# Weights of a recurrent block loaded in smaller and later pieces, with fewer filler matmuls at both ends

## What was changed

The first weights come as four transfers of about 64 KB, two on each of two queues, and the first block of x is third on ScalarE's queue. The feed-forward weights and the third and fourth parts of x are no longer issued together but after the 4th, 11th and 19th tanh of the chain; x comes in five parts instead of four. The fillers ahead of the first product are four of 496 columns and one of 128 instead of six of 496, those of the tail (before the last block's transposition) four instead of eight. The biases of the first 40 columns are read as broadcasts of a column rather than from tiles that GpSimd fills, and ScalarE loads its table by an instruction of its own rather than by a first tanh.

```diff
--- before.py
+++ after.py
@@ -34,9 +34,9 @@
 RSQRT_MAGIC = 0x5F3759DF - 0x40000000 - 0x00400000
 NEWTON = 3
 X_EARLY = 8
-X_CHUNKS = [(0, BLK), (BLK, 2 * BLK), (2 * BLK, X_EARLY * BLK),
+X_CHUNKS = [(0, BLK), (BLK, 2 * BLK), (2 * BLK, 4 * BLK), (4 * BLK, X_EARLY * BLK),
             (X_EARLY * BLK, SEQ * BATCH)]
-TAIL_WARM = 8
+TAIL_WARM = 4
 WARM = 512
 COLS = 32
 HEAD = 40
@@ -76,8 +76,8 @@
         mix_x_T = sb("mix_x_T", [D, D])
         z_col = sb("z_col", [D, 1])
         z_wide = sb("z_wide", [D, BLK])
-        bi_head, bs_head = sb("bi_head", [D, HEAD - BATCH]), sb("bs_head", [D, HEAD - BATCH])
-        tanh_first = sb("tanh_first", [D, BATCH])
+
+        bi_head, bs_head = (c.to_broadcast([D, HEAD - BATCH]) for c in (bi_col, bs_col))
         out_bias = sb("out_bias", [D, D])
         warm = sb("warm", [128, 512], mybir.dt.bfloat16)
         ones = sb("ones", [128, BLK])
@@ -134,7 +134,6 @@
         warm_ready = sem("warm_ready")
         consts_ready = sem("consts_ready")
         products = sem("products")
-        head_ready = sem("head_ready")
         folded = sem("folded")
         weights_ready = sem("weights_ready")
         x_blk_ready = sem("x_blk_ready")
@@ -159,18 +158,24 @@
 
         @block.sync
         def _(sp):
-            sp.dma_start(wc[:, D:3 * D], w_chain[:, D:3 * D]).then_inc(bwi_loaded, 16)
+            sp.dma_start(wc[:, D:2 * D], w_chain[:, D:2 * D]).then_inc(bwi_loaded, 16)
             sp.dma_start(wc[:, 0:D], w_chain[:, 0:D]).then_inc(aws_loaded, 16)
-            sp.wait_ge(bwi_loaded, 16)
+            sp.wait_ge(bwi_loaded, 32)
             sp.wait_ge(aws_loaded, 32)
             a, b = X_CHUNKS[1]
             sp.dma_start(x_sb[:, a:b], x_t[:, a:b]).then_inc(x_loaded[1], 16)
             sp.dma_start(wo[:], w_out[:, :]).then_inc(wo_loaded, 16)
             sp.dma_start(bo_sb[:], bo_row[:, :]).then_inc(wo_loaded, 16)
+
+            sp.wait_ge(h_ready, 4)
+            sp.dma_start(wgu_int[:], w_gate_up[:, :]).then_inc(ffn_loaded, 16)
+            sp.wait_ge(h_ready, 11)
+            sp.dma_start(wd_int[:], w_down[:, :]).then_inc(ffn_loaded, 16)
             a, b = X_CHUNKS[2]
             sp.dma_start(x_sb[:, a:b], x_t[:, a:b]).then_inc(x_loaded[2], 16)
-            sp.dma_start(wgu_int[:], w_gate_up[:, :]).then_inc(ffn_loaded, 16)
-            sp.dma_start(wd_int[:], w_down[:, :]).then_inc(ffn_loaded, 16)
+            sp.wait_ge(h_ready, 19)
+            a, b = X_CHUNKS[3]
+            sp.dma_start(x_sb[:, a:b], x_t[:, a:b]).then_inc(x_loaded[3], 16)
 
             def store(k, parity):
                 sp.wait_ge(y_ready, k + 2)
@@ -179,8 +184,8 @@
             store(0, 0)
             store(1, 1)
 
-            a, b = X_CHUNKS[3]
-            sp.dma_start(x_sb[:, a:b], x_t[:, a:b]).then_inc(x_loaded[3], 16)
+            a, b = X_CHUNKS[4]
+            sp.dma_start(x_sb[:, a:b], x_t[:, a:b]).then_inc(x_loaded[4], 16)
             with nc.sync.Fori(1, NBLK // 2 - 1) as j:
                 store(j * 2, 0)
                 store(j * 2 + 1, 1)
@@ -205,13 +210,6 @@
             nc.gpsimd.memset(x_sb[:, SEQ * BATCH:], 0.0).then_inc(consts_ready, 1)
             nc.gpsimd.memset(minus_half[:], -0.5).then_inc(consts_ready, 1)
             pool.wait_ge(consts_ready, 6)
-
-
-            pool.wait_ge(aws_loaded, 32)
-            nc.gpsimd.tensor_scalar(bi_head[:], ones[:, 0:HEAD - BATCH], bi_col, None,
-                                    ALU.mult).then_inc(head_ready, 1)
-            nc.gpsimd.tensor_scalar(bs_head[:], ones[:, 0:HEAD - BATCH], bs_col, None,
-                                    ALU.mult).then_inc(head_ready, 1)
 
             def copy_x(k, parity, first=False):
 
@@ -230,10 +228,13 @@
             pool.wait_ge(x_loaded[1], 16)
             copy_x(1, 1, first=True)
             pool.wait_ge(x_loaded[2], 16)
-            with nc.gpsimd.Fori(1, X_EARLY // 2) as j:
+            copy_x(2, 0)
+            copy_x(3, 1)
+            pool.wait_ge(x_loaded[3], 16)
+            with nc.gpsimd.Fori(2, X_EARLY // 2) as j:
                 copy_x(j * 2, 0)
                 copy_x(j * 2 + 1, 1)
-            pool.wait_ge(x_loaded[3], 16)
+            pool.wait_ge(x_loaded[4], 16)
             with nc.gpsimd.Fori(X_EARLY // 2, NBLK // 2) as j:
                 copy_x(j * 2, 0)
                 copy_x(j * 2 + 1, 1)
@@ -249,11 +250,10 @@
         @block.scalar
         def _(act):
             a, b = X_CHUNKS[0]
+            act.dma_start(wc[:, 2 * D:3 * D], w_chain[:, 2 * D:3 * D]).then_inc(bwi_loaded, 16)
             act.dma_start(wc[:, 3 * D:4 * D + 2], w_chain[:, 3 * D:4 * D + 2]).then_inc(aws_loaded, 16)
             act.dma_start(x_sb[:, a:b], x_t[:, a:b]).then_inc(x_loaded[0], 16)
-
-            act.wait_ge(warm_ready, 1)
-            nc.scalar.activation(tanh_first[:], warm[:, 0:BATCH], TANH)
+            nc.scalar.preload_act_table(TANH)
 
             def chain_tanh(k, i, parity):
                 act.wait_ge(z_ready, k * STEPS + i + 1)
@@ -391,24 +391,22 @@
                         mix_x(parity)
 
             pe.wait_ge(warm_ready, 1)
-            for _ in range(6):
-                keep_warm(496)
-
-
-            pe.wait_ge(bwi_loaded, 16)
+            for columns in (496, 496, 496, 496, 128):
+                keep_warm(columns)
+
+
+            pe.wait_ge(bwi_loaded, 32)
             mm(gate_ps[:, 0:D], Wi, B_T, start=True, stop=True).then_inc(products, 1)
             pe.wait_ge(aws_loaded, 32)
             mm(up_ps[:, 0:D], Ws, A_T, start=True, stop=True).then_inc(products, 1)
 
-            pe.wait_ge(head_ready, 1)
             mm(z(0, 0, 0), B_T, bi_head[:, 0:BATCH], start=True, stop=False)
             pe.wait_ge(folded, 1)
             pe.wait_ge(x_loaded[0], 16)
             mm(z(0, 0, 0), BWi_T, x_sb[:, 0:BATCH], start=False, stop=True).then_inc(z_ready, 1)
             mm(pre[1][:, BATCH:HEAD], BWi_T, x_sb[:, BATCH:HEAD], start=True, stop=False)
-            mm(pre[1][:, BATCH:HEAD], B_T, bi_head[:], start=False, stop=False)
-            pe.wait_ge(head_ready, 2)
-            mm(pre[1][:, BATCH:HEAD], A_T, bs_head[:], start=False, stop=False)
+            mm(pre[1][:, BATCH:HEAD], B_T, bi_head, start=False, stop=False)
+            mm(pre[1][:, BATCH:HEAD], A_T, bs_head, start=False, stop=False)
             pe.wait_ge(folded, 2)
             mm(pre[1][:, BATCH:HEAD], AWs_T, x_sb[:, 0:HEAD - BATCH], start=False, stop=True)
```

## The program it belongs to

```python
u = x @ Wi.T + bi ;  sp = x @ Ws.T + bs
for t in range(512):                       # state: 8 x 128, starts at zero
    state = tanh(state @ A.T + u[t] @ B.T) + sp[t]
    ys[t] = state @ C.T
x = layernorm(x + ys @ Wo.T + bo)
gate, up = x @ (w_gate/127).T, x @ (w_up/127).T
x = layernorm(x + (silu(gate) * up) @ (w_down/127).T)
```

## Baseline

| what | before |
|---|---|
| median of 3 runs | 297.13 us |
| the profiled execution: its own time / its span | 295.82 us / 294.1 us |
| TensorE matmul (PE) busy | 263.5 us, 90% |
| VectorE (DVE) / ScalarE (ACT) busy | 188.0 us, 64% / 108.9 us, 37% |
| chain that ended last, shares of the span | PE 59%, ACT 28%, issue 11% |
| a tanh of the chain, mean of one | 178 ns |
| granted clock of TensorE | 1.00 in every stretch looked at |
| first transfers: 128 KB of weights, 65 KB of weights, 64 KB of x, issue to landing | 2.5, 2.6, 2.6 us |
| gate and up weights (384 KB), down weights (192 KB), issue to landing | 4.2, 5.0 us |
| rescaling of the gate and up weights, of the down weights | 0.54 us from 11.94, 0.34 us from 12.41 |

### Its profile

How to read it: one execution, slowest core, us unless ns; L and a number is a source line. 1 busy time by engine, 2 the same in 40 slices (tenths; PEclk the granted TensorE clock), 3 DMA queues, 4 the chain that set the end, 5 groups by cost and what they waited for, 6 DMA issues and landing times.

```text
span 294.1 us, 20919 instructions
## 1 busy us (share of the span) xinstructions
PE 263.5 (90%) x8654; PEld 127.7 (43%) x8654; DVE 188.0 (64%) x857; ACT 108.9 (37%) x610; POOL 13.6 (5%) x48
## 2 busy tenths in 40 slices
PE   7899999999999999999999999999999999999994
PEld 4344444444444444444444444444444444444452
DVE  1346767667666667666667666766766666766664
ACT  3333333334333434333434333433333333333320
POOL 3000000000000000000000000000000000000001
PEclk9999999999999999999999999999999999999999
DMA  4300060000000000000000000000000000000000
GB/s 104 105 4 6 14 223 9 10 9 0 9 9 9 9 9 9 0 9 9 9 9 9 0 9 9 9 9 9 1 8 9 9 9 9 9 0 9 9 11 20
DMA packets 6063, 5.37 MB, mean 18 GB/s; under 512 B 673, under 2 KB 5666, under 8 KB 5922
## 3 DMA queue, kind: packets, MB, share of 16 engines
q1 hardware_dynamic: 5762, 5.05, 5.5%
q10 hardware_dynamic: 288, 0.13, 0.2%
HBM read 3.08 MB, written 2.10 MB: 18 GB/s over the span
## 4 chain that ended last, share of the span: by engine, by line
PE 59%; ACT 28%; issue 11%; DVE 1%; POOL 0%; POOLq 0%; DVEq 0%
ACT h L260 28%; PE pre_odd L292 26%; PE pre_even L292 25%; PE gate_ps L292 5%; PE down_ps L292 2%; PE warm_ps L292 1%; POOL root L245 0%; POOLq L51 0%; PE mix_odd L292 0%; DVE var_eps L656 0%; DVE stats L495 0%; DVE prev_x_T L601 0%; DVE mv L501 0%; DVE y L666 0%; DVE x L666 0%
## 5 line engine op out<-in xcount | busy, mean ns | idle before, releaser
L260 ACT ACTIVATE h<-pre_odd 128x8 f32<-128x8 f32 x260 | 46.2, 178 | 87.5 <-PE pre_odd L292 87.5
L292 PE MATMUL pre_odd<-h,wc 128*32 128x8 f32 x2080 | 64.6, 186 | 13.0
L260 ACT ACTIVATE h<-pre_even 128x8 f32<-128x8 f32 x251 | 44.6, 178 | 84.8 <-PE pre_even L292 84.8
L292 PEld LDWEIGHTS pre_odd<-h,wc 128*32 128x32 f32 x2080 | 40.9, 108 | 80.0 <-ACT h L260 78.1
L292 PE MATMUL pre_even<-h,wc 128*32 128x8 f32 x2008 | 62.4, 186 | 12.1
L292 PEld LDWEIGHTS pre_even<-h,wc 128*32 128x32 f32 x2008 | 39.5, 108 | 77.1 <-ACT h L260 75.5
L292 PE MATMUL up_ps<-x_T,wgu 128*32 128x128 f32 x752 | 38.1, 274 | 0.0
L292 PE MATMUL down_ps<-wd,hid 128*32 128x128 f32 x744 | 37.3, 274 | 0.0
L292 PE MATMUL gate_ps<-x_T,wgu 128*32 128x128 f32 x752 | 29.8, 274 | 0.0
L569 DVE SCALAR_TENSOR_TENSOR gt<-th,gate_ps 128x384 f32<-128x384 f32 x31 | 17.2, 555 | 18.3 <-ACT th L265 18.3
L265 ACT ACTIVATE th<-gate_ps 128x128 f32<-128x128 f32 x94 | 25.5, 272 | 0.0
(11 more groups left out here) (116 smaller groups left out, 264.7 us busy)
## 6 DMA issues: line engine op xcount, KB each, us to landing
out<-y SPq DMA_DIRECT2D x32, 64.0 KB, 1.6
x_sb<-x_t SPq DMA_DIRECT2D x1, 1536.0 KB, 6.4
x_sb<-x_t SPq DMA_DIRECT2D x1, 384.0 KB, 4.4
wgu_int<-w_gate_up SPq DMA_DIRECT2D x1, 384.0 KB, 4.2
wd_int<-w_down SPq DMA_DIRECT2D x1, 192.0 KB, 5.0
wc<-w_chain SPq DMA_DIRECT2D x1, 128.0 KB, 2.5
wo<-w_out SPq DMA_DIRECT2D x1, 128.0 KB
wc<-w_chain ACTq DMA_DIRECT2D x1, 65.0 KB, 2.6
```

Source lines behind the costliest of these rows:

```text
L260: nc.scalar.activation(h[:, parity, i * BATCH:(i + 1) * BATCH], z(k, i, parity), TANH).then_inc(h_ready, 1)
L292: last = nc.tensor.matmul(out[c:c + COLS, :], lhsT[:, c:c + COLS], rhs, start=start, stop=stop, skip_group_check=True)
```

## Forecast, written ahead of the run

The prediction took a serial chain of 512 TensorE products and ScalarE tanhs as the bound. Head 0.35, middle -0.1 and tail 0.45 sum to 0.7 us saved, from 297.1 to 296.4 us, range 295.3 to 297.4.

## Measured

The kernel now needs 0.7% less time.

The kernel after takes 295.09 us, the median of four runs (294.93 to 295.14), against 297.27 us before (now four runs, 296.85 to 298.14): a ratio of 0.993, with a 95% interval of 0.9906 to 0.9954, or 2.2 us less. The scatter fell as well, from 1.3 us to 0.2 us. The profiled execution took 295.14 us, with a span of 293.4 us.

A forecast was written before the change was run, and what follows sets the result against it.

The forecast's parts named there:

- only what moves the first step, a stall near the first block's normalization, or the last block's path can count: Whole kernel: the change leaves the chain's 512 steps, about 0.55 us apart, alone and acts only at both ends.
- First step earlier by 0.35 us: Head: five shorter fillers end near 3.0, so the first product starts near 3.3, when the weights land, not 3.71.
- TensorE slow for longer with fewer fillers: Head or tail: full pace late or lost; with a late weight landing costs about 2 us net, 299 us; slower 0.10.
- A late landing of the down-projection weights: Middle: weights issued near 10.7, VectorE free near 14.0, just where the first statistics start; 0.1 us counted as cost.
- Tail shorter by 0.45 us with four fillers instead of eight: Tail: four fillers take near 0.85 us instead of 1.91, so the last block's turn starts near 286.35, not 286.82.

## Afterwards

### Why the prediction was wrong

The forecast was 296.4 us with a range from 295.3 to 297.4 and "within 0.5%"; measured were 295.09 us, 0.7% less than the 297.27 us before.

**Main cause: in its ordinary executions the kernel before lost some 1.4 us near 10 us because TensorE had no instructions.** They come to it in transfers of 16 KB, and the first of these in the trace had to make its way through 960 KB of weights and x issued just ahead. In a repeated, held-up execution of the unchanged kernel that transfer started between 8.75 and 9.00 us and not between 6.25 and 6.50; TensorE stood still for 1.57 us with no releaser but "issue", and then worked for some 3 us at half the granted clock. With the feed-forward weights and the later parts of x issued only after the 4th, 11th and 19th tanh (the late issue), and nothing else changed, the kernel took 296.06 us instead of 297.43 on the same chip, and its trace has no gap. With the late issue, and 1536 KB that nothing reads loaded when the fourth instruction transfer was due, that transfer came 4 us later, TensorE stood still for 1.93 us there, and the kernel took 297.98 us (on another chip, where the kernel before took 297.28). That shows that the crowd of transfers does it, and not what they carry. And TensorE stopped at the end of a block of instructions each time: after 446 matmuls and weight loads in three executions with the early issue (one of the unchanged kernel, one with only the head changed, one with only the tail changed), and 768 instructions further, three times 256, with the extra load. How many executions of before are so held up is read from their times alone: of 16, two lay near 296.05 us, the time without a gap, and the others from 296.67 to 298.79.

**The step that failed** was the claim of the prediction that "only what moves the first step, a stall near the first block's normalization, or the last block's path can count". A fourth thing counted, TensorE's wait for instructions behind the early bulk transfers, worth 1.4 us of the 2.2. It could not be read from the one trace of before, which has no gap; but its own time, 295.82 us, lay 1.0 us below the fastest of the three timed runs (296.85). The forecast took 0.7 us off the median of 297.1, though the rows that gave the 0.7 came from an execution that was already 1.3 us faster than that median. Taken off the profiled execution's own time they give 295.1, the measured 295.09.

Point by point, by the two traces:

- First step earlier by 0.35 us, forecast from fewer fillers: 0.37 us, from 5.01 to 4.64. The product had started at 3.71, behind the fillers; now it starts at 3.20, when the weights land (3.38 before). The first block of x, third on its queue, was in time.
- TensorE slow for longer with fewer fillers, named only as part of a risk of 2 us and not in the sum: it came, for 0.2 us. Four steps took 0.59 to 0.61 us instead of 0.55; in two other executions with the changed head it was two and three steps.
- A late landing of the down-projection weights, forecast to cost 0.1 us: nothing. They landed 2.4 us after issue, as estimated, the rescaling ended at 13.8 us, and the statistics followed at once.
- Tail shorter by 0.45 us with four fillers instead of eight: 0.5 us, also when nothing but these fillers was changed, and no slow pace there.

Together 0.69 us, the 0.7 that the forecast gave. That the sum agrees so well is in part luck: the 0.2 us of slow steps, which it left out, stand against the 0.1 us that did not come and a tail that gave a little more. The fault is in what it left out beyond the two traces.

**What each part is worth depends on the others.** Alone, the late issue takes off 1.4 us, the changed head 1.9 us (295.55 against 297.43) and the four tail fillers 1.1 us (296.37), together twice the 2.2 us of the whole change. By the traces the head saves only 0.16 to 0.35 us up to the fifth tanh, and the tail 0.5 us; the rest must be that these executions were held up less: with the head changed, two of five took near 296.5 us and three near 295.5. With the whole change but the early issue put back, the kernel took 295.41 us against 295.09: only four of seven executions were over 0.3 us slower, and none by more than 0.9. The changes to the head thus make the hold-up rarer and shorter too. Why is not shown. In the one trace of that kernel, which was not held up, the first instruction transfer started some 0.4 us earlier than in the first trace of before, and the bulk transfers were issued only 0.17 us earlier (4.84 against 5.01); but in the trace with the head alone changed, with the bulk issued at 4.82, it started only after 7.25. For the shorter hold-ups with the tail alone changed, no run gives a cause.

Left open: why in the first profiled execution of before the instruction transfer started at 6.25 to 6.50 us, past the same crowd. Where the bulk transfers came later, it started between 6.00 and 6.50 too. When it is asked for is in no record.

The Trainium skill, "Runtime: NRT & Kernel Launch", section "Instruction fetch mechanics", says that an engine's sequencer fetches instructions in blocks of 16 KiB over a DMA queue of its own while it executes, and that the cost of crossing into a new block is "mostly hidden". The trace agrees on the 16 KB and the queue; here the cost was not hidden, 1.57 us in the held-up execution of the unchanged kernel and 1.93 us beside the extra load of 1536 KB. The Trainium skill, "DMA: Bandwidth & Descriptors", section "Queues, rings and completion order", says that each DMA engine takes turns between its queues packet by packet, a packet being typically 9 to 17 descriptors. No run here settles whether that held. The extra load was 128 pieces of 12 KB, eight for each of 16 DMA engines when spread evenly: if each piece was such a packet, the instruction transfer should have passed the crowd early, and if an engine's eight pieces were one, it had to wait. It started when the load was over, 4 us later than without it, provided that it was asked for at the same time. Among the 960 KB at the head it started while they were still under way, and with the tail alone changed it took 2.24 us there instead of about 1.

### What to carry to other kernels

Set the profiled execution's own time beside the timed runs before reading a sum from its rows: where it lies outside their range, take the sum off that execution's time, and look for what the others do that it doesn't. In a long unrolled stretch TensorE's instructions come through the same DMA engines as the data, here 16 KB for every 256 instructions, 3.7 to 5.3 us apart, so bulk loads that are needed later are better issued in parts, between the instruction transfers, than all at once early on. A gap with the releaser "issue" ahead of an instruction that waits for nothing, and a late transfer on an "instruction" queue, are its mark.

### What the runs showed of the hardware that was not expected

- TensorE used up one 16 KB instruction transfer with every 256 instructions: it stopped after 446 matmuls and weight loads at the late first transfer, in three executions alike, and 768 instructions later at the late fourth one.
- TensorE went on 1.3 to 1.5 us after a late instruction transfer had landed: in the held-up execution of the unchanged kernel (9.76 to 11.21 us), with only the tail fillers changed (8.94 to 10.40), with only the head changed (9.02 to 10.28) and with the extra load of 1536 KB (24.18 to 25.60). These landings are starts and durations of the transfer in the trace.
- A standstill of 1.57 us (unchanged kernel) or 1.93 us (extra load) was followed by a granted clock of 0.50 for some 3 us; standstills of 0.78 us (only the tail fillers changed) and 0.69 us (only the head changed) were not.
- At the head of the kernel after the granted clock reads 1.00 up to 6.8 us, but a filler group takes 0.61 us, as long as it takes in the held-up execution of the unchanged kernel where the clock is granted at 0.50. The trace's first record of the clock stands at 6.84 us. Ahead of it the durations tell the pace, and the column doesn't.
- The 1536 KB of x that the kernel before loads from 38 us on, with a DMA share of 0.9 to 1.0 from 40 to 43 us, delay no step of its first trace: the last of the eight early instruction transfers is in by then, at 37.6 us.
